# Four chained conditioned layers on eight cores: the base of the up weights added by TensorE, vectors per sequence spread from eight copies, and a new order of the queues

## The chip, the cores and the metric

The program runs on all 8 cores of one Trainium2 chip, each core on its own eighth of the batch, with no traffic between the cores. The time is the device time of the slowest core in microseconds (us). A profile covers one execution, on the slowest of its cores.

The engines are named as in the profile: PE is TensorE (PEld its weight loads), DVE VectorE, ACT ScalarE, POOL GpSimd, SP SyncE, which here only issues DMAs (SPq is its queue). "Granted clock" is the share of TensorE's full clock of 2.4 GHz that the throttle granted; 0.5 is its lower level of 1.2 GHz.

## The reference

The input x has 64 sequences of 64 tokens of 256 features, cond has 64 values for each sequence. Four layers follow each other.

- Layer 0: a root-mean-square norm with a gain from cond, an up product to 2 x 1024 features, value times GELU(gate), a down product with activations rounded to 8 bits per token and ternary weights, and a residual.
- Layer 1: attention with 16 heads and then SwiGLU with 1024 hidden features. Each is preceded by a norm with gain and offset from cond, and what it adds to x is scaled by alpha, which also comes from cond. The second has an output bias.
- Layer 2: an adapter whose weights are made for each sequence. For sequence b, with h = cond[b]:

```python
dWd = ((h_lang @ Wdd.T + bdd) * 0.1).reshape(B, 128, 256)
dWu = ((h_lang @ Wdu.T + bdu) * 0.1).reshape(B, 256, 128)
down = relu(x @ (Wd + dWd).T + bd)
x = x + down @ (Wu + dWu).T + bu
```

- Layer 3: a layer norm with weight and bias, and tanh(cond @ lin_w.T + lin_b) added to each sequence.

The matrices Wdd and Wdu are the bulk of what is read: 2 x 32768 x 64 values, 16.8 MB of the 33.6 MB that a core moves. bdd, bdu, Wd and Wu do not depend on the sequence; 0.1 bdu + Wu is what is called the base of the up weights below.

## The kernel before, in words

A core holds 8 sequences, that is 512 tokens, in two groups of 4 sequences (256 tokens). A tile is 128 tokens (2 sequences), so there are 4 tiles. Every engine's program is an order written out by hand: a list of calls at the end of each engine's block, such as `hidden(0,0,0)` or `generate(4)`. An engine works through its list in that order, and a call that waits for a semaphore holds up everything behind it on that engine. The same holds for SP: a DMA is issued when all before it in the list have been issued.

**Layer 0.** `hidden(g,c,i)` (L1263 to L1265) multiplies tile i of group g with chunk c of the up weights, each product as three products of rounded and remaining parts. ACT takes GELU (L589), DVE multiplies (`gated`, L979). Then come the tokens' scales, `quantize` on ACT (L618), `turn_quantized` on PE (L1380), `take_quantized` on ACT (L628) and `down` on PE (L1394).

**Layer 1, attention.** `turn_x(NORM_A,g)`, three projections (`project_q`, `project_k`, L1400, `project_v`, L1424), `scores` (L1442), DVE's `maxima`, `spread_max`, `turned_scores` (L1460, L1466), ACT's `exps`, `weigh` (L1490, which also needs `place_v`, eight small DMAs inside the SBUF, L328), `turn_o` and `output`. `leave_attention` on DVE adds the result to x with alpha out of `by_tok`.

**Layer 1, SwiGLU.** `turn_x(NORM_F,g)`, `gate_value(g,m)` for 8 pieces m (L1263 to L1265 again), `silu` on ACT, `gated_ff` and `low` on DVE, `feed_output(g,m)`; `leave_ff(k)` adds the result to x.

**Layer 2's weights.** The 16 MB of Wdd and Wdu are read in 16 loads of 1 MB, `load_gen(t)` (L311), into a ring of two buffers `gin`. `generate(t)` on PE (L1365, 8 records) multiplies one of them with cond into a bank of its own, `generated(t)` on ACT copies it out, and every second copy is written to HBM by `flush` (L318, four DMAs). Load t waits for `generate(t-2)`, and `generate(t)` for load t and for `generated(t-1)`. After the flushes `load_down` (L337) and `load_up` (L348) read the weights back in the layout of the product, as `wd` and `wu`. The 16 `generate` calls stand spread through PE's list, from the middle of layer 0 to the middle of SwiGLU, and everything behind one of them on PE waits with it.

**The end.** There are three steps k, of 2, 1 and 1 tiles (`LAST`). `turn_last(k)` turns x (L1547), `down_last(k)` is the product with wd (L1570), `relu(k)` is on ACT, `keep_x(k)` brings x + bu into the output's bank by a product with the identity (L1560), and `up_last(k)` adds the product with wu (L1581). Then DVE does the layer norm (`statistics` L1101, `center`, `last_root`, `refine_root` L1123 to L1129, `finish` L1137), and the tile is stored. POOL adds bu to x in place (`add_bu`, L499, once `turn_last` has read x), the base to wd (`add_base_down`, L458) and the base to wu (`add_base_up`, L468, two sequences in each of 4 instructions).

**Vectors per sequence.** Four vectors of 256 for each sequence (two alphas, shift, offset) are made in `by_seq`, sent to HBM (`send_vectors`, L292, 32 KB) and read back so that each of the 128 partitions holds those of its token's sequence for each of the 4 tiles: `by_tok`, 2 MB (`spread_vectors`, L299). That is two DMAs, one for each half of the partitions, and each row of 4 KB in HBM is read by 64 partitions. `leave_attention`, `add_offset`, `leave_ff` and `finish` need it.

## Time and profile before

| what | before |
|---|---|
| time, median of 3 runs (lowest to highest) | 152.79 us (150.97 to 158.88) |
| the profiled execution: its time | 152.44 us |
| its span on the profiled core, and on all 8 cores | 150.5 us, 146.2 to 150.5 us |
| PE busy, PEld busy | 134.2 us (89%), 103.6 us (69%) |
| DVE, ACT, POOL busy | 82.6 us (55%), 78.3 us (52%), 41.1 us (27%) |
| moved by DMA | 33.64 MB, 224 GB/s over the span, 74.5% of 16 engines |
| the chain that ended last | PE 50%, DMA 26%, DVE 9%, SPq 6%, ACT 4% |

The busy time of an engine counts every stretch in which it has an instruction under way; for PE these ends are modelled. The chain that ended last is followed back from the last instruction to what released each step. The granted clock is 0.9 or more in 38 of the 40 slices of the span. The difference between the time and the span, 1.94 us, is what lies around the profiled instructions.

### The profile page before, as it was taken

How to read it: one execution, taken by the hardware profiler on the slowest of the kernel's cores; microseconds unless marked ns; L12 is line 12 of the kernel's file. 1: busy time of each engine (PE TensorE's matmuls, PEld its weight loads, DVE VectorE, ACT ScalarE, POOL GpSimd, SP SyncE). 2: the span in 40 equal slices, each digit the busy share in tenths (PEclk: the TensorE clock that was granted, in tenths of full speed). 3: DMA queues.
4: the chain of work that ended last, by engine and by line, in shares of the span. 5: the costliest groups of instructions: out<-in, count | busy, mean ns of one | idle time of the engine just before them, and what ended most of it. 6: DMA issues, size and time to landing. Idle time of an engine off the chain costs nothing.

```text
span 150.5 us, 3228 instructions; the slowest of 8 cores (146.2 to 150.5 us)
## 1 busy us (share of the span) xinstructions
PE 134.2 (89%) x1244; PEld 103.6 (69%) x1244; DVE 82.6 (55%) x204; ACT 78.3 (52%) x160; POOL 41.1 (27%) x44
## 2 busy tenths in 40 slices
PE   7958899989989997999989489999999999999830
PEld 7935675656865684786657189767777999996610
DVE  0369569958486576500566522317582147835893
ACT  3279882195869538397435862635543244371210
POOL 0000000160090160660600084290300490910900
PEclk9999999999999999999999969999999999999997
DMA  4999999987977999749879999669889849000022
GB/s 125 202 264 305 265 351 333 305 309 209 353 180 207 191 353 358 258 85 317 315 226 332 278 301 302 195 264 333 249 266 304 180 102 179 3 0 0 4 70 70
DMA packets 11839, 33.64 MB, mean 224 GB/s; under 512 B 1376, under 2 KB 6184, under 8 KB 9392
## 3 DMA queue, kind: packets, MB, share of 16 engines
q1 hardware_dynamic: 11824, 33.43, 74.5%
q8 instruction: 10, 0.16, 0.6%
q14 instruction: 5, 0.04, 0.1%
HBM read 30.25 MB, written 2.65 MB: 219 GB/s over the span
## 4 chain that ended last, share of the span: by engine, by line
PE 50%; DMA 26%; DVE 9%; SPq 6%; ACT 4%; issue 3%; DVEq 1%; ACTq 0%
DMA gin<-in_genW 26%; PE score L1263 9%; PE gen_bank L1365 9%; PE score L1265 8%; PE score L1264 8%; PE r L1400 2%; PE r L1490 2%; PE r L1570 2%; PE r L1380 2%; PE score L1394 1%; PE r L1507 1%; SPq L263 1%; PE score L1466 1%; ACT h L618 1%; DVE part_max L987 1%
## 5 line engine op out<-in xcount | busy, mean ns | idle before, releaser
L1365 PE MATMUL gen_bank<-gin,gen_cond 128*32 128x512 f32 x128 | 17.0, 605 | 2.2 <-DMA gin<-in_genW 2.0
L1263 PE MATMUL score<-n_hi,ff_hi 128*128 128x256 f32 x64 | 18.8, 294 | 0.0
L1264 PE MATMUL score<-n_lo,ff_hi 128*128 128x256 f32 x64 | 18.1, 283 | 0.0
L1265 PE MATMUL score<-n_hi,ff_lo 128*128 128x256 f32 x64 | 18.0, 282 | 0.0
L686 ACT ACTIVATE gel<-score 128x256 f32<-128x256 f32 x16 | 6.1, 381 | 18.0 <-PE score L1265 17.7
L1263 PE MATMUL score<-up_hi,n_hi 128*128 128x512 f32 x32 | 13.4, 419 | 2.1 <-DVE n_lo L972 1.0
L425 POOL TENSOR_TENSOR ff_lo<-ff_raw,ff_hi 128x512 fp32r<-128x512 f32 x8 | 10.0, 1273 | 16.8 <-ACT ff_hi L528 16.8
L1073 DVE TENSOR_TENSOR f_h<-score,gel 128x256 f32<-128x256 f32 x16 | 6.7, 422 | 14.1 <-ACT gel L686 13.7
L1263 PEld LDWEIGHTS score<-n_hi,ff_hi 128*128 128x128 f32 x64 | 12.2, 190 | 1.8 <-DVE f_h L1073 0.8
L1265 PE MATMUL score<-up_hi,n_lo 128*128 128x512 f32 x32 | 12.6, 395 | 0.0
L1264 PE MATMUL score<-up_lo,n_hi 128*128 128x512 f32 x32 | 12.6, 393 | 0.0
L1264 PEld LDWEIGHTS score<-n_lo,ff_hi 128*128 128x128 f32 x64 | 12.2, 191 | 0.0
L1265 PEld LDWEIGHTS score<-n_hi,ff_lo 128*128 128x128 f32 x64 | 12.2, 190 | 0.0
L979 DVE SCALAR_TENSOR_TENSOR h<-score,rstd,gel 128x256 f32<-128x256 f32 x16 | 7.6, 479 | 6.1 <-ACT gel L589 6.1
L637 ACT ACTIVATE gout<-gen_bank 128x512 f32<-128x512 f32 x16 | 9.4, 588 | 2.5 <-PE gen_bank L1365 2.5
L1079 DVE TENSOR_TENSOR f_lo<-f_h,f_hi 128x256 fp32r<-128x256 f32 x16 | 8.5, 540 | 3.2 <-ACT f_hi L696 3.2
L1263 PEld LDWEIGHTS score<-up_hi,n_hi 128*128 128x128 f32 x32 | 6.0, 188 | 6.2 <-DVE h L979 1.9
L589 ACT ACTIVATE gel<-score,rstd 128x256 f32<-128x256 f32 x16 | 7.1, 469 | 6.0 <-PE score L1265 6.0
L1263 PE MATMUL score<-out_hi,f_hi 128*128 128x256 f32 x32 | 9.4, 294 | 0.0
L1265 PE MATMUL score<-out_hi,f_lo 128*128 128x256 f32 x32 | 9.0, 282 | 0.0
L1264 PE MATMUL score<-out_lo,f_hi 128*128 128x256 f32 x32 | 9.0, 282 | 0.0
L480 POOL TENSOR_TENSOR by_seq<-by_seq,out_rows 8x256 f32<-8x256 f32 x1 | 0.7, 723 | 26.6 <-ACT by_seq L601 26.6
(172 smaller groups left out, 310.8 us busy)
## 6 DMA issues: line engine op xcount, KB each, us to landing
gin<-in_genW SPq DMA_DIRECT2D x16, 1024.0 KB, 8.0
up_raw<-in_upT SPq DMA_DIRECT2D x4, 512.0 KB, 8.6
ff_raw<-in_ffT SPq DMA_DIRECT2D x4, 512.0 KB, 11.6
by_tok<-seq_vectors SPq DMA_DIRECT2D x2, 1024.0 KB, 15.3
generated<-gout SPq DMA_DIRECT2D x32, 64.0 KB, 4.9
down_raw<-in_downT SPq DMA_DIRECT2D x1, 1024.0 KB, 15.2
out_raw<-in_outT SPq DMA_DIRECT2D x1, 1024.0 KB, 20.8
qkvo<-in_qkvoT SPq DMA_DIRECT2D x1, 1024.0 KB, 25.3
```

The source lines that it names most:

```text
L425: nc.gpsimd.tensor_tensor(lo[:, k], raw[:, k], hi[:, k].bitcast(F32), ALU.subtract).then_inc(lo_sem, 1)
L589: nc.scalar.activation(gel[:, n % 2], score[:, n % HIDDEN_RING, UP_CHUNK:2 * UP_CHUNK], ACT.Gelu, scale=rstd[:, 2 * g + i:2 * g + i + 1]). ...
L637: nc.scalar.activation(gout[:, f % 2, t % FLUSH], gen_bank[:], ACT.Copy).then_inc(gen_taken, 1)
L686: nc.scalar.activation(gel[:, n % 2], score[:, n % 2, 0:GT], ACT.Silu).then_inc(f_act, 1)
L979: nc.vector.scalar_tensor_tensor(out=h[:, at, span(c, UP_CHUNK)], in0=score[:, n % HIDDEN_RING, 0:UP_CHUNK], scalar=rstd[:, at:at + 1], in ...
L1073: nc.vector.tensor_tensor(f_h[:, n % 2], score[:, n % 2, GT:2 * GT], gel[:, n % 2], ALU.mult).then_inc(f_mult, 1)
L1079: nc.vector.tensor_tensor(f_lo[g][:, m % F_RING], f_h[:, n % 2], f_hi[g][:, m % F_RING].bitcast(F32), ALU.subtract).then_inc(f_low, 1)
L1263: nc.tensor.matmul(out_, w_hi, a_hi, start=start, stop=False, skip_group_check=quiet)
L1264: nc.tensor.matmul(out_, w_hi, a_lo, start=False, stop=False, skip_group_check=quiet)
L1265: return nc.tensor.matmul(out_, w_lo, a_hi, start=False, stop=stop, skip_group_check=quiet)
L1365: mm = nc.tensor.matmul(gen_bank[32 * i:32 * i + 32, :], gen_cond[:], gin[:, t % GEN_RING, span(i, BANK)], start=True, stop=True, tile_pos ...
L1380: mm = nc.tensor.transpose(r[half][:, span(m, P)], h[:, 2 * g + i, span(half * 4 + m, P)], ident)
```

## The change

- `spread_vectors` becomes four DMAs, one for each tile, each into all 128 partitions. Each sequence's row now stands in HBM in 8 copies (`COPIES`), which `send_vectors` writes in one DMA (256 KB); each copy is read by 8 partitions. What waited for 32 on `tok_in` waits for 64.
- `add_base_up` goes from POOL. `up_last(k)` instead multiplies `narrow` (the relu's result, turned) with the base, once for each tile, into the same bank ahead of the products with wu. It waits for wu's load and the base itself.
- `add_bu` writes x + bu to a buffer of its own (`x_bu`, the place of `n_f`), so that it waits for `leave_ff` and not for `turn_last`; `keep_x` multiplies that buffer.
- All six lists are in a new order.

In the new order `generate(0)` to `generate(4)` stand ahead of `turn_quantized(1,0,0)` (before: 0 and 1), `generate(5)` to `generate(8)` between there and `weigh(0,0)` (before: 2 to 5), `generate(9)` to `generate(11)` ahead of `weigh(1,0)` (before: 6 to 9), and 12 to 15 behind it (before: 10 to 15). ACT's list follows that, with `root_table()` behind `relu(0)`, `round_out(0)` and `round_out(1)` ahead of `gelu(1,1,1)`, and DVE's list moved by a few places. The diff follows without the declarations, the waits on `tok_in`, and the lists of ACT and DVE.

```diff
@@ -50,6 +50,7 @@
 ROOT_STEPS = 2
 ROOT_OPS = 2 + 4 * ROOT_STEPS
 LIN_B, WEIGHT, BIAS = range(3)
+COPIES = 8
 LAST_ROOT_OPS = 5
 LAST = ((0, 2), (2, 1), (3, 1))
 V_ALPHA_A, V_ALPHA_F, V_SHIFT, V_OFFSET = range(4)
@@ -166,6 +167,7 @@
         xn = [place(f"xn_{g}", [P, 2, D], F32, xn_at[g]) for g in range(GROUPS)]
         z_w = [place(f"z_w_{g}", [P, 2, D], F32, xn_at[g]) for g in range(GROUPS)]
         n_f = [sb(f"n_f_{g}", [P, HALVES, GT]) for g in range(GROUPS)]
+        x_bu = n_f
         n_hi = [sb(f"n_hi_{g}", [P, HALVES, GT], F32R) for g in range(GROUPS)]
         n_lo = [sb(f"n_lo_{g}", [P, HALVES, GT], F32R) for g in range(GROUPS)]
         ms = sb("ms", [P, 8 + TILES])
@@ -192,7 +194,7 @@
         l_stats, l_mv = sb("l_stats", [P, TILES, 6]), sb("l_mv", [P, TILES, 2])
         l_root = sb("l_root", [P, 3, TILES])
 
-        seq_vectors = nc.dram_tensor("seq_vectors", [TILES, 2, 4, D], F32, kind="Internal").ap()
+        seq_vectors = nc.dram_tensor("seq_vectors", [TILES, 2, COPIES, 4, D], F32, kind="Internal").ap()
         scratch = nc.dram_tensor("generated", [2, 2 * NB, GEN_TILES // 2, QUARTERS, BANK], F32, kind="Internal").ap()
 
         x_in, small_in, gw_in, cw_in, row_in, lin_in, base_ready = (
@@ -289,14 +291,15 @@
                 def send_vectors():
 
                     sp.wait_ge(seq_made, 4)
-                    sp.dma_start(seq_vectors.rearrange("n e v d -> (n e) v d"), by_seq[:]).then_inc(seq_sent, 16)
+                    src = by_seq[:].rearrange("b v d -> b (v d)").unsqueeze(1).broadcast_to([NB, COPIES, 4 * D])
+                    sp.dma_start(seq_vectors.rearrange("n e c v d -> (n e) c (v d)"), src).then_inc(seq_sent, 16)
 
                 def spread_vectors():
 
                     sp.wait_ge(seq_sent, 16)
-                    for e in range(2):
-                        src = seq_vectors[:, e].rearrange("n v d -> n (v d)").unsqueeze(0).broadcast_to([L, TILES, 4 * D])
-                        sp.dma_start(by_tok[e * L:(e + 1) * L].rearrange("p n v d -> p n (v d)"), src).then_inc(tok_in, 16)
+                    for n in range(TILES):
+                        src = seq_vectors[n].rearrange("e c v d -> (e c) (v d)").unsqueeze(1).broadcast_to([2 * COPIES, L // COPIES, 4 * D])
+                        sp.dma_start(by_tok[:, n].rearrange("p v d -> p (v d)"), src).then_inc(tok_in, 16)
 
                 def load_base():
                     sp.dma_start(base_in[:], base).then_inc(base_ready, 16)
@@ -368,41 +371,41 @@
                 load_down0()
                 load_condition()
                 load_rows()
+                load_ff(0)
                 load_gen(0)
-                load_ff(0)
+                load_gen(1)
                 load_out()
-                load_gen(1)
-                load_qkvo()
-                send_vectors()
                 load_gen(2)
                 load_gen(3)
-                spread_vectors()
+                send_vectors()
+                load_ff(1)
                 load_gen(4)
-                load_ff(1)
+                load_qkvo()
                 flush(0)
                 load_gen(5)
-                load_ff(2)
-                place_v(0)
                 load_gen(6)
+                spread_vectors()
                 flush(1)
                 load_gen(7)
+                load_gen(8)
                 flush(2)
-                load_gen(8)
+                place_v(0)
                 load_gen(9)
-                place_v(1)
-                load_ff(3)
+                load_ff(2)
                 flush(3)
                 load_gen(10)
                 load_gen(11)
-                load_base()
+                place_v(1)
+                load_ff(3)
                 load_gen(12)
+                load_gen(13)
                 flush(4)
-                load_gen(13)
-                flush(5)
                 load_gen(14)
                 load_gen(15)
+                load_base()
+                flush(5)
+                flush(6)
                 load_down()
-                flush(6)
                 flush(7)
                 load_up()
                 store(0,0)
@@ -457,15 +460,6 @@
                     for g in range(GROUPS):
                         nc.gpsimd.tensor_tensor(wd[:, half, seqs(g)], wd[:, half, seqs(g)], over_second(base_in[:, 0, half * BN:(half + 1) * BN], GB),
                                                 ALU.add).then_inc(wd_ready, 1)
-
-                def add_base_up(g):
-
-                    if g == 0:
-                        pool.wait_ge(wu_in, 32)
-                        pool.wait_ge(base_made, 4)
-                    for pair in range(PAIRS):
-                        at = span(g * PAIRS + pair, 2)
-                        nc.gpsimd.tensor_tensor(wu[:, at], wu[:, at], over_second(base_in[:, 2], 2), ALU.add).then_inc(wu_ready, 1)
 
                 def spread_selection():
 
@@ -494,31 +488,30 @@
                 def add_bu(k):
 
                     pool.wait_ge(row_taken, 1)
-                    pool.wait_ge(last_turned, k + 1)
+                    pool.wait_ge(xf_done, k + 1)
                     first, n = LAST[k]
-                    nc.gpsimd.tensor_tensor(x[:, first:first + n], x[:, first:first + n], over_second(bu_row, n), ALU.add).then_inc(xz_ready, 1)
+                    at = slice(first % 2, first % 2 + n)
+                    nc.gpsimd.tensor_tensor(x_bu[first // 2][:, at], x[:, first:first + n], over_second(bu_row, n), ALU.add).then_inc(xz_ready, 1)
 
 
                 finish_vectors()
                 clear_values(0)
+                constants()
+                rest_of_out(0)
+                rest_of_ff(0)
                 clear_values(1)
-                constants()
                 spread_selection()
-                rest_of_ff(0)
-                rest_of_out(0)
                 rest_of_out(1)
                 rest_of_ff(1)
+                add_offset(0)
                 rest_of_ff(2)
                 rest_of_ff(3)
                 make_base()
-                add_offset(0)
+                add_base_down(0)
                 add_offset(1)
-                add_base_down(0)
+                add_bu(0)
                 add_base_down(1)
-                add_bu(0)
-                add_base_up(0)
                 add_bu(1)
-                add_base_up(1)
                 add_bu(2)
 
 
...
@@ -1557,7 +1550,7 @@
                         pe.wait_ge(gen_taken, GEN_TILES)
                     first, n = LAST[k]
                     for i in range(first % 2, first % 2 + n):
-                        nc.tensor.matmul(z_bank[i][:, 0:D], ident, x[:, first // 2 * 2 + i], start=True, stop=False, skip_group_check=True)
+                        nc.tensor.matmul(z_bank[i][:, 0:D], ident, x_bu[first // 2][:, i], start=True, stop=False, skip_group_check=True)
 
                 def down_last(k):
 
@@ -1575,7 +1568,10 @@
 
                     pe.wait_ge(relu_ready, k + 1)
                     first, n = LAST[k]
-                    pe.wait_ge(wu_ready, first + n)
+                    pe.wait_ge(wu_in, 32)
+                    pe.wait_ge(base_made, 4)
+                    for i in range(first % 2, first % 2 + n):
+                        nc.tensor.matmul(z_bank[i][:, 0:D], narrow[:, span(i, P)], base_in[:, 2], start=False, stop=False, skip_group_check=True)
                     for b in range(2 * n):
                         i, e, at = first % 2 + b // 2, b % 2, first % 2 * 2 + b
                         mm = nc.tensor.matmul(z_bank[i][e * L:(e + 1) * L, 0:D], narrow[:, span(at, L)], wu[:, 2 * first + b],
@@ -1595,9 +1591,9 @@
                 warm(8)
                 warm(9)
                 warm(10)
+                warm(11)
                 row_vectors()
                 turn_in(0)
-                warm(11)
                 first_gain()
                 turn_in(1)
                 hidden(0,0,0)
@@ -1607,124 +1603,124 @@
                 hidden(0,2,0)
                 hidden(0,2,1)
                 hidden(0,3,0)
+                hidden(0,3,1)
                 condition_vectors()
                 weight_mean()
-                hidden(0,3,1)
+                hidden(1,0,0)
                 condition_rows()
                 generate(0)
-                hidden(1,0,0)
                 hidden(1,0,1)
+                generate(1)
                 hidden(1,1,0)
                 hidden(1,1,1)
-                generate(1)
                 hidden(1,2,0)
                 turn_quantized(0,0,0)
+                turn_quantized(0,0,1)
+                generate(2)
                 hidden(1,2,1)
                 hidden(1,3,0)
                 hidden(1,3,1)
-                turn_quantized(0,0,1)
+                generate(3)
                 turn_quantized(0,1,0)
                 turn_quantized(0,1,1)
                 down(0,0)
                 down(0,1)
+                generate(4)
                 turn_quantized(1,0,0)
                 turn_quantized(1,0,1)
-                generate(2)
                 down(1,0)
                 turn_quantized(1,1,0)
+                turn_x(NORM_A,0)
                 turn_quantized(1,1,1)
-                turn_x(NORM_A,0)
-                generate(3)
                 down(1,1)
                 project_q(0)
                 project_k(0)
                 project_v(0)
+                scores(0,0)
                 turn_x(NORM_A,1)
-                scores(0,0)
                 scores(0,1)
+                generate(5)
                 scores(0,2)
                 scores(0,3)
-                generate(4)
                 project_q(1)
+                generate(6)
                 spread_max(0)
-                project_k(1)
                 turned_scores(0,0)
                 turned_scores(0,1)
                 turned_scores(0,2)
                 turned_scores(0,3)
-                generate(5)
+                generate(7)
+                project_k(1)
                 project_v(1)
+                generate(8)
                 weigh(0,0)
                 weigh(0,1)
-                generate(6)
                 scores(1,0)
                 scores(1,1)
                 scores(1,2)
                 scores(1,3)
                 turn_o(0)
-                generate(7)
+                generate(9)
                 output(0)
                 spread_max(1)
                 turned_scores(1,0)
                 turned_scores(1,1)
                 turned_scores(1,2)
                 turned_scores(1,3)
-                generate(8)
+                generate(10)
                 turn_x(NORM_F,0)
-                generate(9)
+                generate(11)
                 weigh(1,0)
                 weigh(1,1)
                 gate_value(0,0)
+                turn_o(1)
                 gate_value(0,1)
-                turn_o(1)
-                generate(10)
+                output(1)
                 gate_value(0,2)
                 gate_value(0,3)
-                generate(11)
+                generate(12)
+                gate_value(0,4)
+                generate(13)
                 feed_output(0,0)
-                output(1)
-                gate_value(0,4)
-                generate(12)
                 gate_value(0,5)
                 gate_value(0,6)
-                generate(13)
+                feed_output(0,1)
                 turn_x(NORM_F,1)
-                feed_output(0,1)
                 feed_output(0,2)
                 gate_value(0,7)
-                generate(14)
                 feed_output(0,3)
                 feed_output(0,4)
+                feed_output(0,5)
+                generate(14)
                 gate_value(1,0)
+                gate_value(1,1)
+                gate_value(1,2)
                 generate(15)
-                feed_output(0,5)
+                gate_value(1,3)
+                gate_value(1,4)
                 feed_output(0,6)
                 feed_output(0,7)
                 feed_output(1,0)
-                gate_value(1,1)
-                gate_value(1,2)
-                gate_value(1,3)
-                gate_value(1,4)
+                feed_output(1,1)
                 gate_value(1,5)
-                feed_output(1,1)
-                turn_last(0)
                 gate_value(1,6)
                 gate_value(1,7)
                 feed_output(1,2)
                 feed_output(1,3)
+                turn_last(0)
                 feed_output(1,4)
                 feed_output(1,5)
                 feed_output(1,6)
                 feed_output(1,7)
                 down_last(0)
                 keep_x(0)
+                turn_last(1)
                 up_last(0)
-                turn_last(1)
+                turn_last(2)
                 down_last(1)
-                turn_last(2)
+                down_last(2)
                 keep_x(1)
                 up_last(1)
-                down_last(2)
                 keep_x(2)
                 up_last(2)
 
```

## Rows read from the trace of the kernel before

**Rows 1.** Cores view, column by column core, span and mean granted clock of TensorE.

```profile
core 4: 150.5 us, clock 0.983
```

**Rows 2.** Windows: stretch, length, busy by engine, granted clock, DMA share, GB/s.

```profile
26.00:42.00 16.00, 15.34 (x79) 10.44 (x76) 11.48 (x23) 9.86 (x21) 3.75 (x4) 1.00 0.89 295
42.00:54.00 12.00, 11.12 (x83) 7.84 (x83) 7.98 (x25) 8.68 (x22) 4.69 (x10) 1.00 0.88 197
54.00:70.00 16.00, 15.06 (x219) 11.38 (x218) 6.58 (x15) 10.52 (x16) 6.21 (x5) 1.00 0.81 276
70.00:84.00 14.00, 12.88 (x268) 8.64 (x266) 7.21 (x20) 7.15 (x15) 2.51 (x2) 1.00 0.89 283
84.00:87.00 3.00, 1.06 (x9) 0.19 (x9) 1.94 (x3) 2.19 (x3) 0.03 (x1) 1.00 1.08 289
87.00:92.00 5.00, 5.00 (x76) 4.91 (x77) 1.36 (x4) 2.83 (x3) 4.94 (x4) 0.66 1.04 310
92.00:120.00 28.00, 28.00 (x221) 21.91 (x220) 12.18 (x34) 11.98 (x31) 6.87 (x7) 1.00 0.85 260
```

**Rows 3.** Timeline of PE: start, length, engine, line, operation, tiles, count, wait before.

```profile
41.05 1.04 PE L1380 MATMUL r<-small_sb,h 128*128 128x128 f32 x8
...
45.34 1.27 PE L1380 MATMUL r<-small_sb,h 128*128 128x128 f32 x8 [0.54 <-ACT h L618]
...
51.84 3.62 PE L1400 MATMUL r<-n_f,qkvo 128*128 128x256 f32 x16
...
58.75 1.20 PE L1442 MATMUL score<-kB,qT 32*64 32x128 f32 x64 [0.79 <-ACT kB L649]
...
70.39 2.07 PE L1490 MATMUL r<-vB,pr 128*64 128x48 f32 x64
...
87.00 3.33 PE L1490 MATMUL r<-vB,pr 128*64 128x48 f32 x64 [0.78 <-issue]
...
90.26 0.58 PE L1263 MATMUL score<-n_hi,ff_hi 128*128 128x256 f32 x1
...
134.94 1.90 PE L1570 MATMUL r<-x2T,wd 128*128 128x64 f32 x16
```

**Rows 4.** Pieces of the chain that ended last: start, length, what.

```profile
10.43 23.46 DMA gin<-in_genW
...
76.44 8.67 DMA gin<-in_genW
...
94.04 1.00 PE gen_bank L1365 x8
...
137.32 0.43 PE gen_bank L1560 x2
```

**Rows 5.** Tile gin: time from a DMA's issue to its landing.

```profile
DMA to landing us min/median/max: 5.7/8.0/23.5
```

**Rows 6.** Tile vB: the same, for the eight small DMAs.

```profile
DMA to landing us min/median/max: 2.8/4.4/6.9
```

**Rows 7.** Timeline of SP's queue: start, length of issuing, four DMAs.

```profile
76.89 3.76 SPq L328 DMA_DIRECT2D vB<-vT  x4
```

**Rows 8.** Tile by_tok: issue to landing of its two DMAs.

```profile
DMA to landing us min/median/max: 12.5/15.3/18.2
```

**Rows 9.** Windows of two other stretches, columns as in Rows 2.

```profile
42.00:46.00 4.00, 3.12 (x26) 2.42 (x25) 3.24 (x9) 2.81 (x6) 2.84 (x7) 1.00 0.62 127
58.00:60.00 2.00, 1.25 (x68) 1.11 (x72) 1.40 (x3) 2.00 (x4) 0.00 (x0) 1.00 1.03 350
```

**Rows 10.** Timeline of DVE, from the end of the program.

```profile
141.44 1.03 DVE L1125 TENSOR_TENSOR l_root<-l_root 128x2 f32<-128x2 f32 x1
...
145.14 0.43 DVE L1101 BATCH_NORM_STATS2 l_stats<-gen_bank 128x6 f32<-128x256 f32 x1
...
146.48 0.16 DVE L1125 TENSOR_TENSOR l_root<-l_root 128x2 f32<-128x2 f32 x1
```

**Rows 11.** Timeline of POOL in the same stretch.

```profile
139.97 2.49 POOL L468 TENSOR_TENSOR wu<-wu,base_in 128x512 f32<-128x512 f32 x2
```

156 lines of the change are left out of this document (78 added, 78 removed).

## The prediction

> **What bounds the kernel now.** I read the cores first, then the page's busy times, the windows by stage, PE's timeline, and last the chain and the DMA rows. The profiled core has a span of 150.5 [rows 1]; its execution took 152.44, which is 0.35 under the median of the runs shown (152.79), and the sum below is made against 152.44.
>
> The windows show three stages. From 92 to 120 PE has work in 28.00 of 28.00 us at the full clock: there only less PE work makes the program shorter. From 26 to 87 PE idles, a little in each stretch: 0.66, 0.88, 0.94, 1.12 and 1.94 us, 5.5 in all, while the DMA share lies between 0.81 and 1.08 [rows 2]. From 87 to 92 it never idles, but the granted clock is 0.66, just after a stretch in which PE was busy for 1.06 of 3.00 us [rows 2]; the same `weigh` product takes 3.33 us there and took 2.07 at the full clock [rows 3]. The third stage begins where the last feed-forward product ends, at 134.94 [rows 3], and lasts 15.6 us.
>
> So the time is PE's list plus its holes. The chain says why there are holes between 70 and 87: `generate(8)` and `generate(9)` stand in PE's list where their load has not landed, 8.67 us after its issue in the longer case [rows 4], and no other work may pass them. A load takes 8.0 us in the median from issue to landing [rows 5], and with two buffers load t+2 is issued only when `generate(t)` is done. Averages hide this: DMA is neither idle nor full, and late only where PE asks.
>
> **The change, part by part.** I walk along PE's list by landmarks of the timeline [rows 3]; a `generate` costs 1.00 us of PE [rows 4].
>
> *Layer 0, to the end of the last `hidden`.* Before, this point is 41.05. The new list has one `generate` more by then (1.00) and one `turn_quantized` more (0.45, half of the first piece of row 41.05, which covers two). `out` is now loaded behind load 1, which before landed at 33.89 [rows 4]; one MB less ahead of it at the 295 GB/s of this stretch [rows 2] is 3.5 us earlier, 30.4, and PE asks for it at about 29.6. So a wait of 0.8 stays where there was one of 0.66, and some 0.6 of small waits ahead of it go: 42.0.
>
> *To `turn_quantized(1,0,0)`.* `generate(3)`, two turns (0.9), two `down` (1.9), `generate(4)`: 46.8 to 46.9, against 45.34. Before, PE waited 0.54 here for `quantize` [rows 3]; that ACT work is now covered. Load 4 is issued at 37.6, when `generate(2)` is done; with 8.0 it lands at 45.6, just in time.
>
> *To `project_q(0)`.* Before 6.50 us with two `generate` in it, which filled the copies and the rounding on ACT. Now none stands there: 4.50 of work plus about 1.0 for turns waiting for `quantize(1,1)` and `scale_x`, which nothing covers any more. 52.4 against 51.84.
>
> *To `weigh(0,0)`.* Before 18.55 with two `generate`. Now four: +2.00; the 0.79 of waiting for k [rows 3] goes, since `k_part(0)` stands ahead of `scale_x` and a score product covers the turn; of the rest of 0.94 [rows 2] and the drains around it I take another 0.3. 19.5, so 71.9 with nine `generate` done, against 70.39 with six.
>
> *To the first `gate_value`.* Before 19.87 with four `generate`, now three: -1.00. The idle 1.12 and 1.94 and the 1.26 of the slow clock (3.33 less 2.07) go, 4.3 [rows 2, 3]; about 0.8 comes back where `turned_scores(1)` waits for its maximum and `turn_x` for `scale_x`. Another 0.4 of drains goes. 15.0: 86.9 against 90.26.
>
> *To the end of feed-forward.* Before 44.68, with no hole; six `generate` were in it, now four: 42.7, hence 129.6.
>
> *Loads that are late.* Here the walk asks of the ring more than before. Load 7 is issued when `generate(5)` is done, at about 60.3, and lands with 8.0 at 68.3; PE asks at 66.3: 2.0. Load 11, issued after `generate(9)`, is late by up to 0.8, of which a part hides behind the exponentials. I take 2.0 together. With the shortest landing, 5.7, it is nothing; the longest, 23.5, is load 1's, issued into a queue full of other loads, and is kept for a rival.
>
> *`place_v(1)`* now stands behind load 11 on SP, which waits for `generate(9)`. Its four DMAs took 3.76 us to issue and up to 6.9 to land [rows 6, 7], and `weigh(1,0)` needs them. Issued from 78, they land at 86.2 (median 4.4) to 88.7; PE asks at about 85.5 to 87. Between 0 and 2; I take 0.6. That makes 132.2 for the end of feed-forward.
>
> *The spread of `by_tok`.* Before, its DMAs landed after 12.5 and 18.2 us [rows 8], and where hardly anything else was queued, from 42 to 46, the core moved 127 GB/s at a DMA share of 0.62; an ordinary load stretch reaches 350 [rows 9]. For 2.1 MB that bounds it at 16.5 and 6.0 us. It now stands behind load 6 (issued at 47, landed by 52 to 55) and nothing more is asked of SP's queue before 60.3, so at 8 us or less it costs nothing. I take the fast end: eight readers to a row instead of 64 bring it nearest to the row of the ordinary loads. [...] Writing 256 KB instead of 32 KB costs DMA 0.6 us at 350 GB/s, and nobody waits for it: the spread is issued 13 us later.
>
> *The end.* PE's work there: `down_last` 1.73 for two tiles and half for each other, 3.6 in all; four `keep_x` at 0.43 [rows 4], 1.7; four new base products of that same shape, 1.7; the products with wu, 0.5 to a tile with their weight loads, 2.0; two turns, 0.45. 9.5 us without a hole. Before, without the base products it was 7.8, yet the last tile's statistics began 10.2 us after the start [rows 3, 10]: over 2 us were waits, for the turned x, for POOL's sum of x and bu, and for DVE. The new list puts `turn_last(1)` and `turn_last(2)` ahead of products and takes POOL out, so the base products fill old holes. `root_table` behind `relu(0)` ends its load some 3.9 us in; `down_last(1)` wants its x at 4.9. On DVE one small step took 1.03 us beside POOL's sums for wu and 0.16 without [rows 10, 11]; those sums are gone. Statistics then begin at about 9.7 and the 5.4 behind them stay: 15.1 against 15.6. If the base products were not covered, +1.7; if they cost nothing, -1.2.
>
> **Sum.** 132.2 + 15.1 = 147.3 for the span; with the 1.94 around it 149.2. The drains that I did not count as won (each hole costs PE some 0.1 more than its idle shows, and about nine go) take 0.4 off: 148.8. That is 2.4% under 152.44.
>
> **The rivals.**
>
> *The spread stays slow.* If the cost is not the shared rows but the path into the partitions, 2.1 MB at 127 GB/s end at 68 to 69. `flush(1)` stands behind it, `generated(6)` on ACT waits for that flush, and `v_part`, the exponentials and `generate(7)` wait for ACT. That is 4 to 5 us at `weigh(0)`: 153.3, no change. For it: DMA of little else was slow [rows 9]. Against: a landing that early is not asked for, and 16.5 us is the worst reading of a mixed stretch. 0.16.
>
> *The holes move.* The list gives the fill of 45 to 52 away, and PE may wait in as many places as before, for ACT copies. If only the slow clock and half of the idle are won, 1.3 + 2.8, and late loads and `place_v` take their 2.6 back, it is 151.0. 0.19.
>
> *The ring of two sets the pace (slower).* Five `generate` now stand in the first 47 us and the gap between `generate(t)` and `generate(t+2)` is barely 8 us at loads 2, 4, 7, 9 and 11. Each us of landing above 8 then counts up to five times, since a late `generate` also issues the next load late. At 10 us it is 148.8 + 10 = 159, slower; it decides at about 9.3. For it: 8.67 was seen [rows 4], and load 1 took 23.46 behind the first queue. Against: the queue is shorter at each of these places than at the start. 0.13.
>
> *Nothing in the way:* landings at 6 and no wait for `place_v`: 148.8 - 2.6 = 146.2; I count it with the forecast, together 0.52.
>
> **How the numbers follow.** About 2%, 3 us, is what a measurement of this kernel can tell from no change. The forecast case spans 145 to 150 and is faster in nearly all of it (0.49 of its 0.52); its upper end (0.03), the slow spread (0.16) and the moved holes (0.19) are within 2%, 0.38 together; the ring is slower, 0.13. The range holds the forecast, the moved holes and the slow spread, 145.2 to 154.0, and leaves out the ring and a little of each end.
>
> **What would show it.** Right: in the profile after, idle PE from 26 to 87 down from 5.5 to about 4, no stretch of low clock before the first `gate_value`, which begins near 89; load landings about 8; `by_tok` landing within 10 us of its issue without gen loads ahead; the last feed-forward product ending near 132; statistics of the last tile 9.5 to 10 us later. Wrong: waits of `generate` on its load that sum to over 4 us, a granted clock of 0.5 in any stage, or the end longer than 16 us, which would mean that the base products are not covered.

## The result: slower by 9%, at a lower clock

The changed kernel took 165.28 us (median of 5 runs, 164.70 to 170.31), the kernel before 151.17 beside it; the ratio is 1.0916, with a 95% interval of 1.084 to 1.0992. Forecast were 148.8. Single cores of a run can show a lower granted clock than the others, and the comparisons leave runs out in which one die (cores 0 to 3 or 4 to 7) alone did, so the ratio rests on two of these five; in this case that clock is the matter itself, so the counts below take every run.

The profiled execution took 164.8, its longest span is 162.9 (core 3), against 150.5 [rows 1]. First the cores view of the changed kernel (core, span, mean granted clock), then two lines of its page: the busy time of TensorE, and the granted clock in 40 equal slices of the span, in tenths.

```profile
core 3: 162.9 us, clock 0.865
core 4: 161.9 us, clock 0.879
...
PE 148.3 (91%) x1252; PEld 113.7 (70%) x1252; DVE 85.9 (53%) x204; ACT 78.9 (48%) x160; POOL 37.0 (23%) x40
...
PEclk9999999999999598888888888888888888888885
```

All eight cores stand between 0.865 and 0.881, where the kernel before had 0.983 on its slowest core [rows 1]. The row of slices says where: full clock up to 53 us, a slice at 5 tenths and one at 9, and 8 tenths from 61 us on, in no slice more. TensorE is busy for 91% of the span, yet its work is slower.

The windows put a value on it. Columns as in [rows 2]: the six us ahead of `project_q(0)`, the six from its start and two pieces of these on core 4, then core 3 from its fall on.

```profile
49.97:55.97 6.00, 3.61 (x29) 2.66 (x29) 4.38 (x13) 4.53 (x10) 1.76 (x4) 1.00 1.04 301
55.97:61.97 6.00, 6.00 (x42) 4.82 (x40) 4.24 (x13) 3.28 (x8) 3.06 (x3) 0.94 0.93 216
58.00:60.00 2.00, 2.00 (x11) 1.77 (x10) 1.84 (x5) 0.87 (x2) 1.36 (x2) 0.99 0.93 201
60.00:62.00 2.00, 2.00 (x23) 1.26 (x21) 1.16 (x6) 1.44 (x3) 0.00 (x0) 0.81 1.03 246
...
60.69:100.00 39.31, 38.34 (x575) 26.10 (x574) 14.97 (x34) 17.32 (x31) 6.29 (x5) 0.81 0.88 265
100.00:147.00 47.00, 47.00 (x337) 42.00 (x336) 22.86 (x54) 19.21 (x47) 15.25 (x13) 0.81 0.47 130
```

On core 4 TensorE worked for 3.61 of 6 us, then without a gap in the dense float32 products of the projections, and within those the clock went from 1.00 to 0.81: neither 2.4 GHz nor 1.2 GHz, but 0.81 of the higher. The other seven cores fall between 59 and 61 us too, and on core 3 the clock stays at 0.81 until TensorE's last product. What that costs is seen in `weigh(0,0)`, 2.35 against 2.07 [rows 3]. The Trainium skill (TensorE: Matmul & The Clock Gate, Part 1) tells of a peak-current limiter that takes a die to 13/16 of the clock under dense matmuls of three of its cores; the 0.81 agrees. The same place has it take the whole die; here it did not, as the counts below show, and they decide.

TensorE's timeline of core 3 around the projections, then VectorE's and GpSimd's in the same stretch, and at the end one line of each from core 4 (columns as in [rows 3]):

```profile
46.92 1.07 PE L1358 MATMUL gen_bank<-gin,gen_cond 128*32 128x512 f32 x8 [0.84 <-DMA gin<-in_genW]
...
53.01 0.72 PE L1326 MATMUL turn<-small_sb,xn 128*128 128x128 f32 x4 [2.00 <-DVE xn L939]
...
56.09 1.18 PE L1393 MATMUL r<-n_f,qkvo 128*128 128x256 f32 x3
...
44.69 0.99 DVE L1011 TENSOR_SCALAR tok<-tok 128x2 f32<-128x2 f32 x1
45.59 1.32 DVE L1013 TENSOR_SCALAR tok<-tok,wscale 128x2 f32<-128x2 f32 x1
...
48.27 2.43 DVE L904 TENSOR_SCALAR n_root<-ms 128x2 f32<-128x2 f32 x1 [0.58 <-ACT xn L557]
50.74 0.17 DVE L906 TENSOR_SCALAR n_root<-n_root 128x2 int32<-128x2 int32 x1
...
46.84 2.51 POOL L428 TENSOR_TENSOR ff_lo<-ff_raw,ff_hi 128x512 fp32r<-128x512 f32 x2
49.28 1.39 POOL L439 MEMSET vB<- 128x1536 f32 x1
...
53.77 0.63 PE L1326 MATMUL turn<-small_sb,xn 128*128 128x128 f32 x4 [1.25 <-DVE xn L939]
50.27 1.19 DVE L904 TENSOR_SCALAR n_root<-ms 128x2 f32<-128x2 f32 x1 [0.58 <-ACT xn L557]
50.05 1.39 POOL L439 MEMSET vB<- 128x1536 f32 x1
```

`project_q(0)` starts at 56.09, against 51.84 [rows 3]. 2.00 us of that are a wait of `turn_x(NORM_A,0)` for the normalized x, and VectorE is behind it: the first step of the inverse root, two numbers to a partition, took 2.43 us where its neighbour took 0.17. It runs beside the end of GpSimd's sums for the feed-forward weights and the memset behind them (`clear_values(1)`), which the new list put there, and ends with that memset. The two steps of the tokens' scales beside the sums took 0.99 and 1.32, 2.2 us from start to end, and 0.9 in the kernel before. On core 4 the root's step took 1.19, beside the memset alone, but three scale steps took 1.01 to 1.31, and TensorE waits 0.65, 1.10 and 1.25 us at three places, so that `project_q(0)` starts at 55.97 there. The Trainium skill (SBUF — State Buffer, Who interferes with whom) has VectorE and GpSimd share a pair of ports that one instruction holds to its end; the rows agree, as both root steps end within 0.03 us of the memset.

### The profile page after: what moved, and what is told of

Read it like the earlier page. It is cut to its first block, busy times and chain, and to the rows that moved or that the text cites. A ratio compares the mean times of both kernels' runs of the same rounds, so it can differ in the third digit from the quotient of the medians.

```text
span 162.9 us, 3240 instructions; the slowest of 8 cores (160.3 to 162.9 us)
## 1 busy us (share of the span) xinstructions
PE 148.3 (91%) x1252; PEld 113.7 (70%) x1252; DVE 85.9 (53%) x204; ACT 78.9 (48%) x160; POOL 37.0 (23%) x40
## 4 chain that ended last, share of the span: by engine, by line
PE 78%; DVE 8%; DMA 4%; issue 3%; ACT 3%; SPq 1%; DVEq 0%; ACTq 0%
PE score L1256 13%; PE score L1257 11%; PE score L1258 11%; PE gen_bank L1358 10%; PE r L1393 5%; DMA up_raw<-in_upT 4%; PE r L1483 3%; PE r L1500 3%; PE r L1417 2%; PE score L1459 2%; PE score L1453 2%; PE r L1563 2%; PE score L1435 2%; PE turn L1326 2%; DVE n_root L904 2%
## 5 line engine op out<-in xcount | busy, mean ns | idle before, releaser
L1256 PE MATMUL score<-n_hi,ff_hi 128*128 128x256 f32 x64 | 20.3, 317 | 0.0
L1358 PE MATMUL gen_bank<-gin,gen_cond 128*32 128x512 f32 x128 | 19.2, 675 | 0.9 <-DMA gin<-in_genW 0.8
L1257 PE MATMUL score<-n_lo,ff_hi 128*128 128x256 f32 x64 | 19.5, 305 | 0.0
L1258 PE MATMUL score<-n_hi,ff_lo 128*128 128x256 f32 x64 | 19.5, 304 | 0.0
L1256 PEld LDWEIGHTS score<-n_hi,ff_hi 128*128 128x128 f32 x64 | 14.1, 220 | 3.2 <-issue 2.1
L1257 PEld LDWEIGHTS score<-n_lo,ff_hi 128*128 128x128 f32 x64 | 14.2, 221 | 0.0
L1258 PEld LDWEIGHTS score<-n_hi,ff_lo 128*128 128x128 f32 x64 | 14.2, 221 | 0.0
L679 ACT ACTIVATE gel<-score 128x256 f32<-128x256 f32 x16 | 6.0, 381 | 16.5 <-PE score L1258 16.5
L1066 DVE TENSOR_TENSOR f_h<-score,gel 128x256 f32<-128x256 f32 x16 | 6.6, 421 | 13.9 <-ACT gel L679 13.8
L1072 DVE TENSOR_TENSOR f_lo<-f_h,f_hi 128x256 fp32r<-128x256 f32 x16 | 9.2, 591 | 5.3 <-ACT f_hi L689 5.3
L1256 PE MATMUL score<-out_hi,f_hi 128*128 128x256 f32 x32 | 10.1, 314 | 0.0
L1393 PE MATMUL r<-n_f,qkvo 128*128 128x256 f32 x32 | 8.8, 428 | 0.0
## 6 DMA issues: line engine op xcount, KB each, us to landing
by_tok<-seq_vectors SPq DMA_DIRECT2D x4, 512.0 KB, 13.8
```

Of the source, the lines that this page charges most:

```text
L679: nc.scalar.activation(gel[:, n % 2], score[:, n % 2, 0:GT], ACT.Silu).then_inc(f_act, 1)
L1066: nc.vector.tensor_tensor(f_h[:, n % 2], score[:, n % 2, GT:2 * GT], gel[:, n % 2], ALU.mult).then_inc(f_mult, 1)
L1072: nc.vector.tensor_tensor(f_lo[g][:, m % F_RING], f_h[:, n % 2], f_hi[g][:, m % F_RING].bitcast(F32), ALU.subtract).then_inc(f_low, 1)
L1256: nc.tensor.matmul(out_, w_hi, a_hi, start=start, stop=False, skip_group_check=quiet)
L1257: nc.tensor.matmul(out_, w_hi, a_lo, start=False, stop=False, skip_group_check=quiet)
L1258: return nc.tensor.matmul(out_, w_lo, a_hi, start=False, stop=stop, skip_group_check=quiet)
```

## The experiments

They ran in four groups (e1 to e4, e5 to e8, e9 to e12, e13 to e16), each on one chip with the kernel before beside it. Pairs are cores 0 and 1, 2 and 3, and so on. A pair counts as fallen when both its mean clocks are under 0.9; wherever one core of a pair was, the other was too. "Work ahead" is TensorE's busy time in the six us ahead of `project_q(0)`, from the windows of the profiled execution; the six us are a choice for the comparison and no property of the chip.

| kernel | work ahead | pairs fallen | time, median | ratio to before |
|---|---|---|---|---|
| before | 6.00 | 6 of 52, 1 of 52, 0 of 68, 1 of 68 | 151.2 to 156.0 | |
| changed (result) | 3.3 to 4.0 | 18 of 20 | 165.28 | 1.0916 [1.084, 1.0992] |
| e9, e15: changed again | 3.5 to 5.8 (e9) | 14 of 28, 10 of 24 | 164.75, 165.30 | 1.0905 [1.0827, 1.0983] (e9) |
| e1, e12: its code, old order | 6.00 (e1) | 0 of 40, 0 of 48 | 152.55, 152.51 | 0.9996 [0.9942, 1.005], 1.009 [1.0049, 1.0131] |
| e2: old code, new order | 3.3 to 3.5 | 14 of 20 | 165.84 | |
| e3: old head for GpSimd | 5.2 to 5.3 | 7 of 20 | 167.25 | |
| e4: x zero | 3.5 to 4.9 | 6 of 8 | 165.41 | 1.079 [1.062, 1.096] |
| e5: large fill | 5.75 | 1 of 16 | 164.43 | 1.0833 [1.0746, 1.0921] |
| e10: fill of the right size | 5.1 to 5.75 | 0 of 24 | 154.77 | 1.023 [1.017, 1.0289] |
| e6: hole in the old order | 4.7 | 0 of 16 | 160.22 | 1.0551 [1.0461, 1.064] |
| e11, e13: stall in the old order | 4.9, 3.5 to 4.1 | 2 of 28, 6 of 32 | 153.21, 161.50 | 1.0142 [1.0086, 1.0198], 1.0277 [1.0199, 1.0356] |
| e14: generate calls back | 4.3 to 5.75 | 5 of 32 | 163.34 | 1.0546 [1.043, 1.0662] |
| e7: new list for GpSimd alone | 5.9 to 6.00 | 0 of 16 | 157.60 | 1.0384 [1.0242, 1.0526] |
| e8, e16: old order, new end | 5.3 to 6.00 (e8) | 0 of 40, 2 of 52 | 151.51, 151.96 | 0.9981 [0.9939, 1.0023], 0.9965 [0.992, 1.0009] |

Where no ratio stands, none is on record. A core whose clock was 0.5 for a few us in the six has a larger number there for the same work. Some of the falls are of another kind: mean clocks of 0.82 to 0.83 and not 0.85 to 0.88, which points to a fall long before the projections, though no profile caught one. They are both of e16, the one of e5, the last two of before, two of e15 and one each of the changed kernel's first count, e2, e3, e11 and e14; they come with either order.

**e1, code or order.** The changed code with the lists of all five engines in the order of before:

```
 turn_quantized(0,0,0)
-turn_quantized(0,0,1)
-generate(2)
 hidden(1,2,1)
...
-generate(3)
+turn_quantized(0,0,1)
...
-generate(4)
 turn_quantized(1,0,0)
 turn_quantized(1,0,1)
+generate(2)
 down(1,0)
...
+turn_quantized(1,1,1)
 turn_x(NORM_A,0)
-turn_quantized(1,1,1)
+generate(3)
 down(1,1)
 project_q(0)
```

> The changed code (base by a product, eight copies, x + bu in its own buffer) with all five lists in the order of the kernel before. Theory ORDER (the new order brings the granted clock to 0.81 from about 60 us on, and that is the loss): the clock stays at 0.97 or more on all cores as in the kernel before, and the time is 149 to 153. Rival CODE (the added products or the larger spread draw the clock down): 0.81 again in the second half of the span, mean clock 0.87 to 0.90, 160 to 166.

**e2**, the other half: the code of before with the lists of the changed kernel, `add_base_up(0)` behind `add_base_down(1)`.

> The code of the kernel before (base added by GpSimd, two spread DMAs, x + bu in place) with the lists in the new order, add_base_up put behind add_base_down(1) on POOL. Theory ORDER: a clock of 0.81 from about 60 us on, mean 0.87, time 162 to 168. Rival CODE: mean clock 0.97 or more, 150 to 155.

Measured: 152.55 and 165.84. The columns of e1 (core 0) and e2 (core 0, then core 4):

```profile
44.77:50.77 6.00, 6.00 (x50) 3.56 (x49) 3.53 (x14) 4.90 (x13) 0.00 (x0) 1.00 1.05 239
50.77:56.77 6.00, 5.85 (x30) 4.80 (x28) 4.22 (x13) 2.51 (x8) 3.07 (x3) 1.00 1.00 343
...
core 0: 162.8 us, clock 0.878
core 4: 155.8 us, clock 0.972
```

The order alone brings both the fall and the loss; the base products on TensorE, x and bias on GpSimd and the copies cost nothing to 0.9% in the old order. In the old order TensorE has no gap ahead of the projections: `generate(2)` and `generate(3)` stand among the last `turn_quantized` and `down` calls. And in e2 cores 0 to 3 fell while cores 4 to 7 did not: with the same program, the span is 162.8 with the fall and 155.8 without.

**e3, GpSimd's head in the old order**, all else new:

```
 clear_values(0)
-constants()
-rest_of_out(0)
-rest_of_ff(0)
 clear_values(1)
+constants()
 spread_selection()
+rest_of_ff(0)
+rest_of_out(0)
 rest_of_out(1)
```

> The changed kernel, only the head of POOL's list back in the old order: both clears, constants and the selection ahead of the remainders of ff and out, so that no sum of POOL lies beside the inverse root of NORM_A of group 0. Theory HOLE (the root's first step, 2.43 us beside POOL, makes PE idle 2 us ahead of the projections, and the clock falls to 0.81 when all cores go from that hole to full products): the root's first step takes 0.2, the wait of turn_x goes from 2.0 to under 0.7, the clock stays at 1.0 at 60 us, time 148 to 153. Rival DENSITY (the clock falls because the whole list is fuller, whatever the hole): the hole is gone but the clock falls to 0.81 all the same near 60 us, time 160 to 165.

TensorE's timeline, core 4 of e3, with VectorE's and GpSimd's below it:

```profile
52.66 3.66 PE L1393 MATMUL r<-n_f,qkvo 128*128 128x256 f32 x16
...
62.26 0.63 PE L1326 MATMUL turn<-small_sb,xn 128*128 128x128 f32 x4 [3.82 <-DVE xn L939]
...
54.87 1.19 DVE L906 TENSOR_SCALAR n_root<-n_root 128x2 int32<-128x2 int32 x1
...
59.76 1.18 DVE L914 SCALAR_TENSOR_TENSOR n_root<-n_root 128x2 f32<-128x2 f32 x1
60.98 0.16 DVE L916 TENSOR_TENSOR n_root<-n_root 128x2 f32<-128x2 f32 x1
...
55.99 4.94 POOL L428 TENSOR_TENSOR out_lo<-out_raw,out_hi 128x512 fp32r<-128x512 f32 x4
```

The hole ahead of the first projections is gone, `project_q(0)` starts at 52.66 (forecast: 52.4), and GpSimd's sums meet the root of group 1 instead. Five of its small steps took 1.18 to 1.20 each, nearly as long as one of the four sums (4.94 / 4), and the sixth, when they were over, 0.16. So TensorE waited 3.82 us at `turn_x(NORM_A,1)`. The profiled execution had no fallen pair and took 157.69, against the 148 to 153 expected; in the others 7 pairs fell, and where in their program is not seen. So the collision was moved and not removed, and the fall became rarer, not rare.

**e4, x zero**, to see whether the fall follows the numbers: `xs = np.zeros_like(...)`; the weights and the offsets of the norms stay, and the program returns what belongs to x = 0.

> The changed kernel with x replaced by zeros (its result is that of x = 0): the same instructions in the same order with other values in the products. Theory POWER (0.81 answers to what the products switch, not to the instruction schedule): the clock stays at 1.0 past 60 us, and the time, 149 to 153, is what the changed kernel takes at the full clock. Rival SCHEDULE (the clock is set by which instructions run when): 0.81 again, 163 to 166.

6 of 8 pairs fell, 165.41: x does not decide. All operands zero was not tried.

**e5, a fill**, then the same at its right size:

```
+def fill(n):
+    for i in range(n):
+        nc.tensor.matmul(score[0:32, 2, :], gen_cond[:], qkvo[:, i % 3]..., tile_position=(0, 0))
...
+fill(5)
 down(1,0)
 turn_quantized(1,1,0)
+fill(6)
 turn_x(NORM_A,0)
```

> The changed kernel with eleven extra matmuls in TensorE's list that nothing reads (of the shape of the generate calls, 0.25 us each, into a free bank): five ahead of down(1,0), six ahead of turn_x(NORM_A,0), where the changed kernel's TensorE waits 2 to 3 us for ScalarE and VectorE shortly ahead of the first projections. Theory (thin work ahead of the dense projections is what makes the granted clock fall to 0.81 in them): TensorE is then busy for 5 or more of the 6 us ahead of project_q(0), most pairs of cores keep 1.00, and cores that do span 150 to 156 us, a run with all of them 153 to 158. Rival (the fall comes from what else the new order puts beside the projections, or from the new order's denser work as a whole): the clock falls to 0.81 about 4 us into project_q(0) on most cores as before the fill, spans 160 to 164 us, time 165 to 167.

In e5's timeline (core 0) the first five products of the fill, two records each, took 6.17 us, part of it at a clock of 0.5, and the other six 5.34: about 0.9 us each at full clock and not 0.25. Four of a `generate`'s products stand in four column blocks and take 1.06 us together; these stood in one. The first waited for its operand besides:

```profile
52.49 6.17 PE L1320 MATMUL score<-qkvo,gen_cond 128*32 128x512 f32 x10 [2.28 <-DMA qkvo<-in_qkvoT]
```

The fill took 11.5 us in place of 2.75, `project_q(0)` starts at 61.0 to 67.5 on the eight cores, and the time says nothing. The clock does: full on all cores in three of four executions, and the one fall was an early one.

**e9 and e10, the fill sized, with the changed kernel on the same chip.** e10 puts four products into four column blocks, as a `generate` does, once ahead of `down(1,0)` and twice ahead of `turn_x(NORM_A,0)`.

```
+for i in range(QUARTERS):
+    nc.tensor.matmul(score[32 * i:32 * i + 32, 2, :], gen_cond[:], cW[:, 0:2]..., tile_position=(0, 32 * i))
```

> The changed kernel unaltered, run beside the next three, so that falls of the clock are counted on one and the same chip: 18 of 20 observed pairs of cores fell to 0.81 so far, 165.3 us. If it comes out so again, the next runs can be read against it; if the pairs mostly keep 1.00 here (time 155 to 158), the fall depends on the chip as well, and e5's full clock says nothing about its fill.

> The fill of e5 at its right size: three sets of four matmuls in four column blocks like a generate (1.05 us a set), one ahead of down(1,0), two ahead of turn_x(NORM_A,0), operands that are loaded long before. In the changed kernel TensorE waited 2 to 3 us there. Theory of the thin stretch: TensorE is busy for 5.5 or more of the 6 us ahead of project_q(0), which starts within 1 us of the changed kernel's 54.6 to 56.2; fewer than a quarter of the pairs fall, spans 150 to 156, time 154 to 158, so faster than the changed kernel by 7 us or more although it does more work. Rival: as many pairs fall as in e9, time 164 to 167.

e9: 164.75; e10: 154.77, with some 3.2 us of dead work added. Windows of e10, core 2, then of e9, core 6 (no fall) and core 2 (fallen):

```profile
49.89:55.89 6.00, 5.63 (x49) 3.09 (x45) 4.12 (x13) 3.96 (x8) 1.19 (x3) 1.00 0.95 307
55.89:61.89 6.00, 6.00 (x45) 4.93 (x44) 4.26 (x13) 3.28 (x8) 3.07 (x3) 1.00 1.02 275
...
48.39:54.39 6.00, 3.61 (x29) 2.66 (x29) 4.39 (x13) 4.54 (x10) 1.76 (x4) 1.00 1.01 288
100.00:134.60 34.60, 34.60 (x288) 30.71 (x287) 17.51 (x44) 14.35 (x39) 13.82 (x12) 1.00 0.59 161
...
49.79:55.79 6.00, 3.56 (x24) 2.44 (x22) 4.31 (x13) 2.96 (x6) 1.38 (x3) 0.87 0.97 270
100.00:145.00 45.00, 45.00 (x322) 40.00 (x321) 21.56 (x50) 19.00 (x47) 14.06 (x12) 0.81 0.48 135
```

This is the experiment that decides: the edit only fills the gaps ahead of the projections, no pair of 24 fell against 14 of 28, and a kernel with more work became 10 us faster. The two cores of e9 give the price of the clock by itself. Both reach `project_q(0)` with the same work behind them (54.39 and 55.79) and end at 149.9 and 162.7:

```profile
134.60 1.89 PE L1563 MATMUL r<-x2T,wd 128*128 128x64 f32 x16
...
145.08 2.24 PE L1563 MATMUL r<-x2T,wd 128*128 128x64 f32 x16
```

To `down_last(0)` 80.2 against 89.3, behind it 15.3 against 17.6: 11.4 us. And core 6 shows the limit of the theory: with the same gap it kept its clock. The gap makes the fall likely; it does not fix it.

**e6, e11, e13: a gap in the old order.** e6 moves `generate(2)` and `generate(3)` behind `project_v(0)`. e11 and e13 let VectorE run 12 and 19 reductions that nothing reads ahead of the root of NORM_A, so that `turn_x(NORM_A,0)` waits.

```
+for i in range(19):
+    nc.vector.tensor_reduce(idle[:, i:i + 1], ones[:], AX.X, ALU.max)
...
 leave0(0,1)
+stall()
 root(NORM_A,0)
```

> The changed code with all five lists in the old order (which kept 1.00 on all cores in all its executions, 152.6 us), but generate(2) and generate(3), 1.05 us each, taken out of the 6 us ahead of project_q(0) and put behind project_v(0) (ScalarE's two copies of their results behind k_part(0)). Theory of the thin stretch: TensorE is then busy for about 3.5 to 4.5 of the 6 us ahead of the projections, and the clock falls to 0.81 in them on a good part of the pairs (a third or more), those cores spanning 158 to 163 us. Rival (something else in the new order): no pair falls, spans 147 to 151, time 151.5 to 154.

> The old order (e1's kernel) with one stall of VectorE: twelve reductions of 128x128 (about 0.2 us each, 2.3 together; nothing reads them) ahead of the inverse root of NORM_A for group 0, so that TensorE waits about 2.3 us at turn_x(NORM_A,0), as in the changed kernel, and everything else is as in e1. Theory of the thin stretch: TensorE busy for 3.5 to 4 of the 6 us ahead of project_q(0), a third or more of the pairs falls to 0.81 in the projections, those cores spanning 158 to 164. Rival (the hole alone doesn't do it): no pair falls, spans 149 to 153, time 153.5 to 156, the price of the stall alone.

> e11 with nineteen reductions in VectorE's stall in place of twelve, 1.4 us more (0.2 us each, as e11's trace has them): TensorE's wait at turn_x(NORM_A,0) should go from 1.1 to 2.5 us and its work in the 6 us ahead of project_q(0) from 4.9 to about 3.5 us, what the changed kernel has there. Theory (an idle stretch of this size is enough by itself): a third or more of the pairs falls to 0.81, those cores spanning 160 to 165 us. Rival (the stretch needs the rest of the new order, or the chip, too): no more than 3 pairs in 28, all others at 1.00, 154 to 156 us.

> e1's kernel again on this chip, as the ground of e11: no pair at 0.81, 151.5 to 153.5 us.

e6 made less of a gap than meant (4.7 us of work ahead, in gaps of 0.6 to 0.7) and no pair fell; its 160.22 come from elsewhere, later `generate` calls that wait for their loads (3.3 to 6.6 us in all on each core). TensorE's timelines of e6 (core 0) and e13 (core 1):

```profile
64.75 1.69 PE L1358 MATMUL gen_bank<-gin,gen_cond 128*32 128x512 f32 x8 [3.54 <-DMA gin<-in_genW]
...
50.95 0.63 PE L1333 MATMUL turn<-small_sb,xn 128*128 128x128 f32 x4 [2.45 <-DVE xn L945]
```

e11's stall made a gap of 1.1, half of what was meant, because VectorE had waited there before; of its two falls one is early. e13 made the 2.45 it should, and 6 of 32 pairs fell, at mean clocks of 0.854 to 0.866, with spans of 162.7 to 165.0. In the same order without a stall, e1 and e12, none of 88 did, and on e13's own chip the kernel before and e16 had 3 of 120, all of the early kind. A gap in front of the projections is thus enough to bring the fall. It is not needed for it: six pairs of the kernel before on the first chip fell at mean clocks of 0.86 to 0.88, in the order without the gap, and no profile shows where. A third or more was expected of e13, and on the same chip the changed kernel had 10 of 24: the expectation is missed, and what else in the new order raises the share stays open.

**e14, the kernel's own work put back**, with e15, the changed kernel beside it:

```
-generate(3)   (behind hidden(1,3,1))
-generate(4)   (behind down(0,1))
+generate(3)
 down(1,0)
 turn_quantized(1,1,0)
+generate(4)
 turn_x(NORM_A,0)
```

> The changed kernel with generate(3) and generate(4) taken from the end of layer 0, where TensorE had other work, and put into its waits: ahead of down(1,0) and of turn_x(NORM_A,0) (ScalarE's two copies moved accordingly). Theory: TensorE is busy for about 5 of the 6 us ahead of project_q(0), which starts 0 to 2 us earlier than in the changed kernel; fewer than a quarter of the pairs fall, and full-clock cores span 148 to 153 us, so 151.5 to 155 us and faster than e10, whose fill was dead work. Rival: the pairs fall as in e15, 163 to 166 us.

> The changed kernel unaltered, for the count of falls on this chip: a third to all of the pairs, 163.5 to 166 us.

Fewer pairs fell, 5 of 32 (one early) against 10 of 24 (two early), which is little to go by, and the time did not follow: 163.34 where 151.5 to 155 was expected. Loads 5 and 6 are issued only when `generate(3)` and `generate(4)` are done, and a core without a fall then spanned 160.8 (core 3; its waits: total, times, longest):

```profile
PE gen_bank L1358 <- DMA gin<-in_genW: 6.4, 2, 5.7
```

So the new order took those calls early for a reason: with two buffers they are also what issues the loads.

**e7, GpSimd's new list alone in the old order.**

> The changed code, TensorE, ScalarE, VectorE and SyncE in the old order, GpSimd alone in the new one (rest_of_out(0), rest_of_ff(0) ahead of clear_values(1)). It tells whether GpSimd's list alone brings the holes. If VectorE's root step is held up by GpSimd's long sums wherever these stand: a step of 1 to 2.5 us in place of 0.16 somewhere in layer 1's first part, a hole of 1 to 3 us in TensorE, and with the theory of the thin stretch some pairs at 0.81; time 153 to 165. If the holes need the other lists too: 152 to 154, no pair at 0.81.

No pair fell and `project_q(0)` kept its place (50.3 to 51.8), but `spread_selection`, now behind `clear_values(1)` and the sums, came late (core 0), and the granted clock went to 0.5 behind that wait:

```profile
64.93 0.50 PE L1453 MATMUL score<-mT,sel 32*128 32x128 f32 x8 [2.93 <-POOL sel L468]
```

157.60: the list costs some 5 us by a third way. GpSimd's sums start only at 57.1 us there, when ScalarE has rounded `out` in the old order; in the changed kernel ScalarE's list has that rounding earlier, the sums start at 44.4 (core 3), and nothing waits for `sel`.

**e8 and e16, only the new end.** The old order up to the end of feed-forward, the new one from `turn_last(0)`, `take_x2T(0)` and `center(0,0)` on:

```
 down_last(0)
 keep_x(0)
+turn_last(1)
 up_last(0)
-turn_last(1)
+turn_last(2)
 down_last(1)
-turn_last(2)
+down_last(2)
 keep_x(1)
```

> The changed code in the old order up to the end of the feed-forward, with the new order only from turn_last(0) on (TensorE), from take_x2T(0) on (ScalarE) and from center(0,0) on (VectorE). At full clock the stretch from down_last(0) to the end took 16.3 us in the old order and 15.2 in the new one, so 151.0 to 152.0 us against 152.6 for the old order, about 1 us less, and the clock stays at 1.00 on all cores. Rival (the end of the new order is only shorter because its cores are at another point): 152.2 to 153.0.

> e8 again, for its interval against the kernel before: 150.5 to 152 us, ratio 0.99 to 1.00; from down_last(0) to the end 15.2 to 15.3 us on all cores, against 16.2 to 16.3 in the old order.

151.51 and 151.96. On core 0 of e8 `down_last(0)` starts here, and the span ends at 145.2:

```profile
129.90 1.89 PE L1563 MATMUL r<-x2T,wd 128*128 128x64 f32 x16
```

That is 15.3 us, against 16.2 in e1 (130.97 to 147.2), so the new order gains 1 us at the end; against the kernel before, 15.6 [rows 1, 3], code and order together gain 0.3. As a whole the two groups of runs stand 0.2 and 0.35% under the kernel before, and both intervals hold 1: the best version found, but not shown faster.

## Why the prediction was wrong

*The end of layer 0*: forecast 42.0, measured 42.24. Right.

*To `turn_quantized(1,0,0)`*: 46.9, measured 47.92, of which 0.84 is the wait for load 4, which "just in time" did not grant.

*To `project_q(0)`*: 52.4, measured 56.09. **This step failed.** It saw that nothing fills the copies and the rounding any more and priced the waits at 1.0; they measured 2.3 on core 3 and 2.6 on core 4. It walked along TensorE and ScalarE, and did not look at what the new GpSimd list puts beside VectorE's small steps: on core 3, 2.43 us for a root step of 0.17, and 0.99 and 1.32 for two of the scales. The prediction had the pattern in its own rows, 1.03 beside a sum and 0.16 without [rows 10, 11], and used it only at the end of the program, where the change took it away. With GpSimd's head put back the start was 52.66 (e3, core 4; 51.8 to 54.4 over the cores).

*From there on the clock*, the larger term, which the sum put at nothing: no step and no rival had the value 0.81. The "slow clock" of the prediction was the 0.5 that follows an idle stretch, a few us long, and that is what the rival of the moved holes priced (1.3 us). The sign it named, "a granted clock of 0.5 in any stage", did appear on core 3, between 53 and 57 us, but it cost only some 0.9 us: from `turn_x(NORM_A,0)` to `project_q(0)` it took 3.08 us there and 2.20 on core 4 at full clock. e10 parts the two errors. Its core 2, at full clock, has `project_q(0)` at 55.89, `weigh(0)` at 77.04 (forecast 71.9, without waits for loads), the first `gate_value` at 93.40 (89.5 with the waits) and the end of feed-forward at

```profile
135.38 1.89 PE L1571 MATMUL r<-x2T,wd 128*128 128x64 f32 x16
```

(132.2), the span 150.7 (147.3). So the hole of 3.5 us is carried to the end almost unchanged, 3.4. The rest of the miss, 162.9 less 150.7, is 12.2, and the two cores of e9 give 11.4 for the clock.

*Late loads* (2.0): one wait of 0.8 in the changed kernel, 0.5 and 2.2 on cores 2 and 0 of e10; the load took 7.5 in the median where 8.0 was assumed [rows 5]. The rival of the ring did not come about in the changed kernel, yet e6 and e14 show its mechanism with one 3.5 and one 5.7 us long.

*The spread of `by_tok`*: forecast at the fast end, 8 or less, against a slow end of 16.5. From issue to landing in the changed kernel and in e10, then in e1 (the copies in the old order, core 0) and in e2 (no copies in the new order, core 0):

```profile
DMA to landing us min/median/max: 11.8/13.8/16.3
...
DMA to landing us min/median/max: 12.0/13.5/15.3
...
DMA to landing us min/median/max: 8.0/10.4/13.8
...
DMA to landing us min/median/max: 16.5/19.3/22.1
```

The choice of the fast end was wrong: nowhere did the last part land within 8 us. The copies, together with four DMAs of half the size, did shorten the landing in either order, in the median from 15.3 [rows 8] to 10.4 in the old one and from 19.3 to 13.8 in the new one; the new order lengthened it again, so that the changed kernel stands near the kernel before. What the copies alone give, no run parts from the smaller DMAs. It cost nothing, since nobody waited for it. The 127 GB/s of [rows 9] had put it at 16.5, nearer to what came. By the Trainium skill (DMA: Bandwidth & Descriptors, Specifications) transfers of 512 bytes and more run at line rate, up to some 358 GB/s for a core. An estimate from that is 5.9 us for the 2.1 MB, and the landings do not agree.

*The end* (15.1): 15.2 to 15.3 at full clock (e8, e9, e10). Right, and the base products were covered; at 0.81 it was 17.6 (e9).

A smaller hole was not foreseen either: the first `hidden` products wait 2.1 us for h at 17 us, where `gelu` now waits for a root that the new VectorE list puts behind `rest_of_up(1)`. In the profiled execution of the changed kernel:

```profile
PE score L1256 <- DVE h L972: 2.1, 1, 2.1
```

The end of layer 0 was met all the same, so something ahead of it was shorter than the sum said; no run parts the two.

## What to carry to other kernels

Where work is taken out of the place at which TensorE waits for other engines, price the gap and also what stands behind it: here waits of 2 to 3 us ahead of dense float32 products, and what led to them, cost 3.5 us by themselves and 11 by the clock. Before reading stage times of two orders against each other, read the granted clock of every core, pair by pair; with cores of both kinds in one run, the program itself gives the price. A step of a few numbers on VectorE beside a long GpSimd sum or memset can take as long as that, so a new GpSimd list is to be laid beside VectorE's timeline, not only its own consumers.
